# Moving the issue of 64 quantised-tile stores from GpSimd to ScalarE

**Profiler page.** The page is one execution under the profiler, slowest core; times in us unless marked ns, Lnnn a source line. Parts: engine busy times, 40 slices in busy tenths (PEclk is TensorE's granted clock), DMA queues, the critical chain, the costliest instruction groups (busy, mean ns, idle before and its releaser), DMA issues.

```text
span 1353.6 us, 17457 instructions; the slowest of 8 cores (1338.8 to 1353.6 us)
## 1 busy us (share of the span) xinstructions
PE 1222.9 (90%) x6408; PEld 575.1 (42%) x6408; DVE 575.9 (43%) x995; ACT 389.6 (29%) x482; POOL 136.0 (10%) x169
## 2 busy tenths in 40 slices
PE   4948977999998999979999986999899989998997
PEld 1424433444444444434444443444344434443443
DVE  0456734447787777455555543113202310231021
ACT  2435852102211211335455431330141014102400
POOL 2200003100000000011121110101100110020001
PEclk9977987999999999989999998999999989999999
DMA  8877749327764565678887789602200320020001
GB/s 273 272 233 219 209 118 286 119 78 241 236 205 170 217 214 213 175 230 272 267 278 272 265 246 281 235 1 94 93 0 1 115 73 1 26 100 32 0 31 62
DMA packets 85523, 218.38 MB, mean 161 GB/s; under 512 B 24224, under 2 KB 32416, under 8 KB 85440
## 3 DMA queue, kind: packets, MB, share of 16 engines
q1 hardware_dynamic: 56400, 170.99, 39.5%
q0 software_dynamic: 12144, 42.09, 8.7%
q10 hardware_dynamic: 16896, 4.20, 1.4%
HBM read 179.49 MB, written 37.75 MB: 160 GB/s over the span
## 4 chain that ended last, share of the span: by engine, by line
PE 70%; DVE 13%; DMA 8%; issue 5%; ACT 2%; SPq 1%; DVEq 0%; POOL 0%; ACTq 0%; POOLq 0%
PE PS L1003 32%; PE PS L1252 17%; PE PS L1296 16%; DMA ST<-wfcT_in 2%; DVE BC L642 2%; DMA R<-wq_in 2%; PE PS L1118 2%; DVE MA L495 2%; DVE amt L593 1%; DVE mcol L713 1%; DVE R L757 1%; DVE bst L526 1%; PE PS L1245 1%; DVE bst L527 1%; PE PS L1282 1%
## 5 line engine op out<-in xcount | busy, mean ns | idle before, releaser
L1003 PE MATMUL PS<-KF,QS 128*128 128x512 bf16 x1024 | 240.9, 387 | 12.5 <-DMA QS<-q_sc 6.4
L1003 PE MATMUL PS<-VT,R 128*128 128x512 bf16 x1024 | 231.4, 382 | 4.6 <-DVE BC L508 3.7
L1252 PE MATMUL PS<-R,KF 128*128 128x512 bf16 x1024 | 228.3, 381 | 0.0
L1296 PE MATMUL PS<-VT,R 128*128 128x512 bf16 x1024 | 226.3, 379 | 0.0
L992 ACT ACTIVATE R<-PS,bfc,qsc 128x512 bf16<-128x512 f32 x128 | 99.4, 778 | 277.4 <-PE PS L1252 277.3
L1003 PEld LDWEIGHTS PS<-KF,QS 128*128 128x128 bf16 x1024 | 100.2, 100 | 128.9 <-issue 23.4
L1003 PEld LDWEIGHTS PS<-VT,R 128*128 128x128 bf16 x1024 | 100.2, 99 | 124.6 <-issue 9.1
L1296 PEld LDWEIGHTS PS<-VT,R 128*128 128x128 bf16 x1024 | 99.5, 98 | 118.7 <-issue 1.0
L1252 PEld LDWEIGHTS PS<-R,KF 128*128 128x128 bf16 x1024 | 98.0, 98 | 122.0 <-issue 9.7
L1003 PE MATMUL PS<-R 128*128 128x512 bf16 x384 | 91.2, 392 | 3.2 <-DVE R L557 3.2
L1003 PE MATMUL PS<-R,BC 128*128 128x512 bf16 x288 | 71.3, 403 | 22.2 <-DVE R L757 13.5
(11 more groups left out here) (131 smaller groups left out, 1052.6 us busy)
## 6 DMA issues: line engine op xcount, KB each, us to landing
ST<-wfcT_in SPq DMA_DIRECT2D x46, 512.0 KB, 7.3
ST<-wpjT_in SPq DMA_DIRECT2D x42, 512.0 KB, 6.8
ST<-wmod_in SPq DMA_DIRECT2D x28, 512.0 KB, 5.3
R<-wpjT_in SPq DMA_DIRECT2D x22, 512.0 KB, 5.3
R<-wmod_in SPq DMA_DIRECT2D x20, 512.0 KB, 7.9
ST<-x_in SPq DMA_DIRECT2D x18, 512.0 KB, 5.9
R<-wfcT_in SPq DMA_DIRECT2D x18, 512.0 KB, 6.9
XR<-x_in POOLq DMA_DIRECT2D x16, 512.0 KB, 5.7
```

The costliest lines, as they stand in the source:

```text
L1003: return e.matmul(out=out, lhsT=lhsT, rhs=rhs, start=(k == 0), stop=(k == n - 1))
L1252: i_ = e.matmul(out=bank(oc % 8), lhsT=KF[:, o:o + 128], rhs=h2(tb)[:, ic * 512:(ic + 1) * 512], start=False, stop=(ic == 7))
L1296: e.matmul(out=bank(BO + vc), lhsT=hid(hc)[:, tt * 128:(tt + 1) * 128], rhs=VT[:, o:o + 512], start=(hc == 0), stop=False)
```

**Starting point.**

| quantity | value |
|---|---|
| time, median of 3 | 1355.88 us (1355.42 to 1359.73) |
| the profiled execution | 1355.11 us, span 1353.6 us on its slowest core |
| TensorE (PE) busy | 1222.9 us, 90% |
| VectorE (DVE) busy | 575.9 us, 43% |
| ScalarE (ACT) busy | 389.6 us, 29% |
| GpSimd (POOL) busy | 136.0 us, 10% |
| the DMA queue that GpSimd fills (q0) | 42.09 MB, 8.7% of 16 engines' span |
| the chain that ended last | PE 70%, DVE 13%, DMA 8%, issue 5%, ACT 2% |

**Reference program.**

```python
mod = (_silu(L0_c) @ L0_wmod).reshape(4, 6, 1, -1)
sa, ca, ga, sb, cb, gb = ...          # ga and gb are pushed away from zero to at least 0.25
h = _layernorm(x) * (1 + ca) + sa
x = x + ga * attention(h)             # one head; k, q, v, then ak = k Wa^T, u = v Wb^T, softmax(q ak^T) u
h = _layernorm(x) * (1 + cb) + sb
x = x + gb * ffn(h)                   # exact gelu; each linear layer as below

def fake_quant_weight(w):             # one scale for a whole matrix
    scale = jnp.max(jnp.abs(w)) / 127
    return jnp.clip(jnp.round(w / scale), -128, 127) * scale   # the forward value
# layer(x) = x fake_quant(W)^T + b + 2 (x A^T) B^T
```

**Change tried.** The stores are taken out of GpSimd's program and put into ScalarE's. There the store of a tile is issued behind the pass of the next tile, and the last one of each group right behind its own pass. Sizes, buffers and semaphores stay.

```diff
         # GpSimd
-            def quant_store(k):
-                e.wait_ge(sm["qz2"], k + 1)
-                e.dma_start(out=w_dst(k), in_=qout[k % NQO]).then_inc(sm[qstore_sem(k)], 16)
-            qk = 0
             for i in range(NQT + 2):
...
-                if i < NQT:
-                    for _j in range(QUANT_A[i] + QUANT_B[i]):
-                        quant_store(qk)
-                        qk += 1
         # ScalarE
+            def quant_store(k):
+                e.wait_ge(sm["qz2"], k + 1)
+                e.dma_start(out=w_dst(k), in_=qout[k % NQO]).then_inc(sm[qstore_sem(k)], 16)
+
...
                 for _j in range(QUANT_A[i]):
                     quant2(qk)
+                    if _j >= 1:
+                        quant_store(qk - 1)
                     qk += 1
+                if QUANT_A[i]:
+                    quant_store(qk - 1)
...
                 for _j in range(QUANT_B[i]):
                     quant2(qk)
+                    if _j >= 1:
+                        quant_store(qk - 1)
                     qk += 1
+                if QUANT_B[i]:
+                    quant_store(qk - 1)
```

**Outcome.** The edit cost 0.93% of the run time.

The changed kernel takes 1371.16 us (median of six executions, 1364.01 to 1438.08) against 1356.18 us before; the ratio is 1.0093, 95% interval 1.0062 to 1.0125. So it is slower by about 13 us. The profiled execution took 1369.3 us, its slowest core (4) 1367.7 us.

The account below looks back on a forecast made before the run. The prediction took TensorE to bound the kernel where tiles are quantised. ScalarE's added issues were hidden, so the sum on TensorE's path was 0: forecast 1356 us, no change, range 1352 to 1361.

Parts of the forecast that it names:

- eight issues of 0.37 us each join ScalarE in an iteration: Lower group of a full iteration: eight passes, so eight store issues on ScalarE, 8 x 0.37 = 2.9 us.
- the correction factor still waits for VectorE's maximum: ScalarE's step before VectorE's rescaling: starts only at 757.0, held by VectorE's maximum; the last store issues end near 756.6.
- 64 issues leave GpSimd, which bounds nothing here: Stretch where tiles are quantised: 64 store issues move from GpSimd to ScalarE's stream; GpSimd was taken to bound nothing.
- the loads behind the first passes start as before: Loads behind the first quantising passes: their start was to stay unchanged, because each store follows the next pass.
- TensorE's 8.7 us wait: Larger piece of TensorE's 10.4 us wait for VectorE's rescaling, 560 to 850 us; said to hang on loads left in place.
- about 1.3 us to spare per iteration: Slack on TensorE's path: the rescaling ends at 758.06, while TensorE has matmuls until 759.07, hiding a small overrun.
- The forecast's way to slower: ScalarE's issues held up to twice 0.37 us: 1.7 us beyond slack, five iterations, about 1364 us; slower overall had chance 0.20.

**Why the prediction was wrong.**

The forecast was no change, 1356 us, with a range up to 1361 us; measured were about 1369 us, slower by 0.93%.

The main cause: GpSimd's queued-up stores had been holding back another transfer, and taking them away let it go. GpSimd's program has, in order, the store of a residual tile, the quantised stores, and the load of the next residual tile (512 KB). VectorE takes a maximum over the scores twice per iteration, once for each half. Without the stores the residual load starts about 5 us after the first maximum (5.2 us in iteration 10) instead of 17 us, which is while the last two weight tiles are being loaded. The last of these loads then takes 10.84 and 10.71 us instead of 7.08 and 8.62 us in iterations 10 and 11 of the slowest core, VectorE quantises the last tile late, its second maximum starts late, and TensorE waits for VectorE's rescaling of the attention weights, which comes behind it. With the residual load held back by a wait and the stores still on ScalarE the kernel took 1354.3 us; with the load issued early and the stores still on GpSimd it took 1368.57 us, ratio 1.0085; with the stores on ScalarE and the load early but at an eighth of its size it took 1357.31 us, ratio 1.0021. So the early load is enough for the cost, and without it the cost is gone.

Point by point:

- That eight issues of 0.37 us each join ScalarE in an iteration, and that the correction factor still waits for VectorE's maximum: right. An issue took 0.34 to 0.36 us in the median, and in iteration 14 ScalarE still idled 1.61 us for VectorE before the correction factor. With the stores on ScalarE and only the residual load put back in its place nothing was lost.
- "64 issues leave GpSimd, which bounds nothing here": this is the step that failed. GpSimd's busy time bounds nothing, but its order did. With 10% busy time it set, by issuing the stores, when the next residual load began. The prediction counted what the stores cost where they go and put at nothing what stands behind them where they leave: the residual loads, 12 us earlier in iteration 10, cost about 13 us in all.
- That the loads behind the first passes start as before, and that TensorE's 8.7 us wait hangs on loads which the change leaves where they are: the weight loads do start as before, right behind the pass that frees their slot, but their landing was taken for given. The last one lengthened by 3.76 us in iteration 10 and 2.09 us in iteration 11.
- That TensorE's path has "about 1.3 us to spare per iteration": this was read in iteration 14 alone and carried to all. In iterations 10 and 11 of the same trace there was none. There the chain that ended last ran through the weight loads (7.08 and 8.62 us), the second maximum began as soon as the last tile was quantised, and in iteration 11 TensorE already waited 1.75 us for the rescaling. So a later landing went through to TensorE. In iterations 13 and 14 of the slowest core, where there was time to spare, the second maximum came 1.0 and 1.2 us later after the first, and the iterations grew by 0.2 and 0.5 us only.
- The forecast's way to slower, ScalarE held up at issue, is not the one that came. Its 1364 us lie near the measured time by luck, since the mechanism was another.

The size adds up on the slowest cores, core 1 before and core 4 after. The laps from the first maximum of one iteration to that of the next, iterations 9 to 14, were, before, 45.0, 34.0, 35.6, 33.7, 33.7 and 34.0 us and, after, 43.6, 40.4, 40.8, 33.7, 33.9 and 34.5 us. The laps of iterations 10 and 11 lose 6.4 and 5.2 us, together 11.6 us, and all six 10.9 us net, since the lap of iteration 9 is shorter. The added waiting there is 3.91 us and 4.10 - 1.75 us, together 6.3 us. The waits, in brackets, in iteration 11 before and in iterations 10 and 11 after:

```profile
657.91 0.61 PE L1118 MATMUL PS<-idb,R 128*128 128x128 bf16 x8 [1.75 <-DVE R L722]
```

```profile
624.35 1.01 PE L1122 MATMUL PS<-idb,R 128*128 128x128 bf16 x8 [3.91 <-DVE R L714]
...
664.91 1.01 PE L1122 MATMUL PS<-idb,R 128*128 128x128 bf16 x8 [4.10 <-DVE R L714]
```

The other 5.3 us fall in stretches in which TensorE was granted half its clock. For each stretch after the change, its bounds and length, then the busy time of TensorE, its weight loads, VectorE, ScalarE and GpSimd, the granted clock, the DMA share and GB/s:

```profile
588.80:622.90 34.10, 31.44 (x169) 14.88 (x167) 17.37 (x30) 14.89 (x15) 1.06 (x2) 1.00 0.63 197
622.90:629.70 6.80, 5.35 (x25) 3.02 (x26) 1.59 (x3) 2.87 (x4) 0.00 (x0) 0.50 1.00 349
629.70:663.90 34.20, 30.91 (x160) 14.40 (x158) 17.51 (x30) 14.48 (x17) 1.16 (x2) 1.00 0.66 198
663.90:670.70 6.80, 5.79 (x26) 3.21 (x27) 1.85 (x3) 3.06 (x4) 0.00 (x0) 0.50 0.95 330
```

Each stretch at 0.50 begins inside one of the two waits (3.91 us up to 624.35, 4.10 us up to 664.91). Before the change the stretch from 655 to 690 us, with the wait of 1.75 us in it, was granted 1.00, and so was that from 621 to 655 us. At half the clock TensorE was busy for 5.35 and 5.79 us; at the full clock that work would take about half as long, an estimate from these rows, so the two stretches cost about 5.6 us, close to the 5.3 us found.

The spans of the two slowest cores differ by 14.1 us, and 3.2 us of that are not in these iterations. On the page the matmuls of the first feed-forward layer take 387 ns in place of 381, 233.2 us in place of 228.3 us in all. Whether that belongs to the change was not tested. Where the loss falls differs from core to core. In the mean over the eight cores of the two profiles, the laps of iterations 9 to 14 lose 0.5, 2.1, 1.1, 0.8, 0.6 and 0.8 us, so a loss in iterations 10 and 11 only is what the two cores compared here show, and not the rule.

**What to carry to other kernels.**

Before instructions are taken out of an in-order engine, look at what stands behind them in its program: they may have held back a transfer that then collides with others. Where loads are on the critical path, give a transfer that is not urgent an explicit wait (here for the last quantising pass), so that its start does not hang on other work in the same stream. An engine's low busy share does not say that it can be left out of account: here GpSimd, busy 10% of the time, set when a transfer began.

**What the runs showed of the hardware.**

The engine that issues a transfer did not shield it from the others. The residual load on GpSimd's queue lengthened the last weight load of iteration 10 on SyncE's queue from 7.08 to 10.84 us with the stores on ScalarE, and to 10.11 us with the stores on GpSimd (slowest core of each profile). The Trainium skill says so under "DMA: Bandwidth & Descriptors", section "Issuing engines are not separate DMA queues": transfers started by the scalar, sync or gpsimd engine run on the same 16 DMA engines and interleave. These runs agree: with the residual load held, moving the stores to another queue left the time at 1354.3 us against 1357.21 us.

The second finding is the price of a short wait. In each of two TensorE waits, of 3.91 and 4.10 us, a stretch of 6.8 us at a granted clock of 0.50 began, that is 1.2 in place of 2.4 GHz, so two waits that added 6.3 us cost 11.6 us.

Issuing a 256 KB store took ScalarE 0.34 to 0.36 us in the median (1.05 us at worst), where GpSimd's issue took 0.54 us.
